# Value products of an attention kernel, issued in pairs of key tiles

**Profiler page.** The page is one execution under the profiler, slowest core; times in us unless marked ns, Lnnn a source line. Parts: engine busy times, 40 slices in busy tenths (PEclk is TensorE's granted clock), DMA queues, the critical chain, the costliest instruction groups (busy, mean ns, idle before and its releaser), DMA issues.

```text
span 532.6 us, 10080 instructions
## 1 busy us (share of the span) xinstructions
PE 485.5 (91%) x3534; PEld 355.5 (67%) x3534; DVE 279.2 (52%) x697; ACT 255.1 (48%) x415; POOL 217.7 (41%) x238
## 2 busy tenths in 40 slices
PE   6978999999998989899787999599999999999991
PEld 3432544565554655455436999599999999999980
DVE  4587568767888577778344438822323223232220
ACT  3320457764684556745762374144544445444420
POOL 6620102213520564164362753755354453255522
PEclk8985899999999999999997999799999999999996
DMA  8566156415250535259684143554444345454321
GB/s 280 176 180 195 35 147 180 146 60 121 73 149 5 160 100 149 76 170 376 198 292 99 22 94 88 149 91 74 76 71 75 76 69 121 140 90 88 62 32 20
DMA packets 40513, 63.98 MB, mean 120 GB/s; under 512 B 4612, under 2 KB 31436, under 8 KB 38896
## 3 DMA queue, kind: packets, MB, share of 16 engines
q1 hardware_dynamic: 31440, 48.87, 30.6%
q0 software_dynamic: 9024, 14.47, 15.5%
HBM read 44.05 MB, written 21.38 MB: 123 GB/s over the span
## 4 chain that ended last, share of the span: by engine, by line
PE 71%; DVE 13%; issue 5%; DMA 4%; POOL 2%; ACT 2%; SPq 1%; POOLq 0%; DVEq 0%; ACTq 0%
PE mx L920 26%; PE st L930 11%; PE mx L993 6%; PE pv L1037 5%; PE misc L972 4%; DVE row_max L1313 4%; PE st L1020 4%; PE misc L1059 2%; PE mx L997 2%; PE st L912 2%; PE misc L964 2%; PE st L1024 1%; PE misc L1071 1%; POOL routed_dram L757 1%; DMA arena<-wk 1%
## 5 line engine op out<-in xcount | busy, mean ns | idle before, releaser
L920 PE MATMUL mx<-arena 128*128 128x128 f32 x1248 | 155.6, 279 | 6.3 <-DVE arena L1223 6.3
L920 PEld LDWEIGHTS mx<-arena 128*128 128x128 f32 x1248 | 151.4, 195 | 8.8 <-DVE arena L1223 7.1
L1313 DVE TENSOR_REDUCE row_max<-mx 128x1 f32<-128x512 f32 (+3 forms) x176 | 108.0, 636 | 28.9 <-PE mx L997 27.5
L827 ACT ACTIVATE arena<-st 128x512 f32<-128x512 f32 (+1 forms) x176 | 92.7, 555 | 46.4 <-PE st L1024 44.0
L860 ACT ACTIVATE arena<-arena 128x2048 f32 x37 | 70.7, 1912 | 53.0 <-PE mx L920 53.0
L1229 DVE TENSOR_TENSOR arena<-arena,mx 128x512 f32<-128x512 f32 x39 | 26.8, 687 | 113.2 <-PE mx L920 113.2
L930 PE MATMUL st<-arena 128*128 x312 | 74.1, 380 | 1.6 <-DVE arena L1245 0.9
L993 PE MATMUL mx<-arena 96*128 96x128 bf16 (+3 forms) x256 | 68.5, 323 | 5.8 <-DVE row_max L1313 4.8
L694 POOL DMA_INDIRECT sum_dram<-arena x25 | 39.7, 1589 | 62.4 <-DVE arena L1245 58.6
L1020 PE MATMUL st<-arena 99*128 99x512 bf16 (+3 forms) x256 | 62.2, 302 | 0.5 <-ACT arena L827 0.3
L930 PEld LDWEIGHTS st<-arena 128*128 128x128 f32 x312 | 56.3, 190 | 8.1 <-issue 2.0
(11 more groups left out here) (191 smaller groups left out, 549.9 us busy)
## 6 DMA issues: line engine op xcount, KB each, us to landing
arena<-w SPq DMA_DIRECT2D x24, 512.0 KB, 8.0
split_dram<-arena SPq DMA_DIRECT2D x16, 384.0 KB, 2.6
arena<-split_dram SPq DMA_DIRECT2D x16, 384.0 KB, 5.1
arena<-routed_dram SPq DMA_DIRECT2D x39, 129.5 KB, 2.1
arena<-split_dram SPq DMA_DIRECT2D x16, 256.0 KB, 5.3
arena<-split_dram SPq DMA_DIRECT2D x16, 128.0 KB, 5.6
arena<-x SPq DMA_DIRECT2D x3, 512.0 KB, 8.6
arena<-wmod SPq DMA_DIRECT2D x3, 512.0 KB, 6.7
```

What stands on the lines that cost most here:

```text
L827: act.activation(probs[k][:, h0:h0 + nh, :], src, ACT.Exp).then_inc(exp_done, 1)
L920: ins = pe.matmul(bank[:, i * P:(i + 1) * P], up_w[k % 2][:, which, j, i * P:(i + 1) * P], xg_cols[:, j, :], start=(i == 0 and j == 0), st ...
L1313: dve.tensor_reduce(row_max[:, u % 2, i, h0:h0 + nh], mx[f % 2][:, 0:nh * w].rearrange("p (h s) -> p h s", h=nh), AX_X, ALU.max).then_inc( ...
```

**Starting point.**

| what | value |
|---|---|
| median of three runs | 534.85 us (532.57 to 537.26) |
| the profiled execution | 534.33 us, span 532.6 us |
| TensorE matmul (PE) busy | 485.5 us, 91% of the span |
| VectorE (DVE), ScalarE (ACT) busy | 279.2 us, 255.1 us |
| share of the chain that ended last: PE, DVE, ACT | 71%, 13%, 2% |
| value products (PE, pv, line 1037), 512 matmuls | 47.0 us busy |

**Reference program.**

```python
att = jnp.einsum('bhtd,bhsd->bhts', q, k) / jnp.sqrt(hd)
att = att + jnp.triu(jnp.full((T, T), neg), k=1)
w = jax.nn.softmax(att, axis=-1)
z = jnp.einsum('bhts,bhsd->bhtd', w, v)
```

**Patch.** The products of key tiles 0 and 1 are put at the place of tile 1, those of tiles 2 and 3 at the place of tile 3. The matmuls themselves and all other steps stay.

```diff
             for g in range(2):
-                for k in range(TT):
+                for k in (1, 3):
                     first, last = WHEN["value_sum"][g]
                     at = (g + (LAST_SLOT[k] + 1) / SLOTS) / 2 + first + (last - first) * k / (TT - 1)
-                    spread(s, (at, at), [("value_sum", 2 * s + g, k)])
+                    spread(s, (at, at), [("value_sum", 2 * s + g, k - 1), ("value_sum", 2 * s + g, k)])
```

**Forecast.** TensorE was taken to bound the attention: 6.5 us saved by 31 joins, less 2 to 3 us coming back, leaves some 4 us, so 531.0 us, range 527.5 to 535.5 us.

**Effect.** Change in run time: +1.2%.

The changed kernel is slower: 539.71 us (median of four runs, 538.40 to 542.53) beside 535.88 us (four runs, 532.57 to 537.26), a ratio of 1.0124 with a 95% interval of 1.0082 to 1.0166. The profiled execution took 538.40 us, its span is 536.7 us: 4.1 us more than that of before. Most of this arises in the attention: the first score fill starts at 59.12 us before and at 59.18 us now, the copy of the last group's `pv` by ScalarE at 276.13 and at 279.61 us, and what follows takes 0.6 us more.

The account below looks back on a forecast made before the run.

Parts of the forecast that it names:

- A join saves 0.21 us, 31 joins 6.5 us of TensorE's time: Value products in attention: joining neighbouring bursts drops one entry and exit, 0.21 us each; 31 joins save 6.5 us.
- TensorE sets the pace: Attention, 60 to 280 us: TensorE waits only 3.1 us for maxima, 0.3 us for exponentials, so trimming its stream shortens it.
- 2 to 3 us come back: Score and maximum fills come closer once tile 0's product moves; VectorE and ScalarE hold TensorE back, returning 2 to 3 us.
- Joining tiles 2 and 3 was counted in full: Joins of key tiles 2 and 3 counted at 0.21 us each, except the last pair, which was joined already.
- The strongest way to slower: In eight units, exponentials held for tile 0's product backlog ScalarE, stalling TensorE about 1.3 us each, ten in all: 538 us.
- A rival formed later: Formed after the prediction, no chance given: during the 1.64 us joined burst no score or maximum fills are made, starving VectorE and ScalarE.

**Why the prediction was wrong.**

Forecast was 531.0 us, 0.7% faster; measured was 1.24% slower (1.0082 to 1.0166). The main cause is that the bursts that were moved had stood in time in which TensorE would otherwise wait: the waits come out at the old place, and the burst is still to be done behind them. In the attention TensorE's waits went from 11.6 to 16.4 us. With key tile 0's products moved late but joined to nothing, the kernel took 541.36 us beside 534.36 (1.0137, 1.0038 to 1.0235); with those products done a second time at their old place in the changed kernel, some 15 us more of matmuls, it took 541.29 us, 1.6 us more than the changed kernel by the medians and 6.6 us more by the two traces.

- *A join saves 0.21 us, 31 joins 6.5 us of TensorE's time.* The size of a join was right and their number was not: four pairs stood back to back before, so there were 27, 27 x 0.21 = 5.7 us. The value products' own busy time fell by 6.1 us, from 47.0 to 40.9; TensorE's as a whole fell by 1.3 us only. The Trainium skill says, in "TensorEngine Tiling (Array Packing)", section "Key Properties": "Changing tiling mode (not just tile) drains the TensorE". The traces fit this, with a size: 6.1 us over 27 joins, about 0.2 us for each time that TensorE enters and leaves the products of 32 columns; that a drain is what takes the time, they do not show.
- *TensorE sets the pace, since it waits only 3.1 us for row maxima and 0.3 us for exponentials; so time taken out of its stream shortens the stretch.* This is the step that failed. The two waits named were not all of them: TensorE waited 11.6 us in that stretch, 8.9 us of it for VectorE. And a short wait in the trace says only that this order of the work leaves little waiting; it does not say that the releasers have slack. In one group looked at closely, taking out a burst worth 1.09 us moved the next work by 0.34 us only, the other 0.75 us came back as waiting, and the joint burst behind it took 0.85 us more than tile 1's had alone; by its end that group had made the loss up, and others, where a wait or a stretch at half clock came on top, took about 2 us more each. Over the attention the wait for row maxima went from 3.1 to 7.5 us. The Trainium skill's page "PSUM — Partial Sum Buffer", section "Engine vs sequencer instructions", says that matmuls start and complete in program order; the timelines agree, in that no later burst ever fills a wait ahead of it.
- *2 to 3 us come back, since fills stand closer and VectorE and ScalarE hold TensorE back more often.* The right mechanism, in one part, and far too small: some 6 us saved on the value products, and a kernel slower by 3.8 us (medians) to 6.6 us (0.0124 x 535.88), make some 10 to 13 us. Nor is it VectorE alone: with the maxima taken over half of the columns the change still cost 4.0 us by the medians (525.80 to 529.80) and 1.2% +- 0.9% by the ratios, as waits for a load, for GpSimd and for other copies stand beside them.
- *Joining tiles 2 and 3 was counted in full.* Alone it changed nothing: 534.64 us beside 534.48 (1.0010). In one group looked at, the two exponentials around the pair stood 2.95 us apart with and without the join; the burst taken from its place had covered the copy that the router's product waits for.
- *The strongest way to slower: the exponentials held for tile 0's late product.* The side came true, and by luck nearly the time (538 us beside 539.71); the reason did not. The exponentials were held, 14.7 us in eight waits. But with that hold alone, 12.2 us in eight waits and TensorE's order unchanged, the kernel took 535.28 us beside 534.37 (1.0019, 0.9984 to 1.0054).
- *A rival formed later, that the long joined burst starves the other engines.* Not needed for tile 0's move, which costs as much without a join. With tiles 0 and 1 joined early, at tile 0's place, the kernel was slower too, 538.27 us beside 534.36 (1.0083), which is what this rival forecast. In that trace the groups run level with those of before up to 173 us, and the place that tile 1's burst left shows a wait of 0.38 us for a maximum; but how much of that loss belongs to the long burst was not separated.

Open stays how the loss divides among the waits: they shift from one releaser to the next when one is relieved, and stretches at half clock add to them. Whether the hold costs more when tile 0's products come late, and why one group waits for a load, was not settled either.

**What to carry to other kernels.**

On an engine that works in order and is shown 91% busy, independent work is also what covers the latencies of the chains around it; before moving or bunching it, ask at each place that it leaves what the next instruction would then wait for, and who sets that time. A saving at the entry to a burst can be worth nothing where the burst stood on a wait, as with tiles 2 and 3 here. A cheap test is to put the work at the old place a second time: if that costs less than its own length, the place was waiting time.

**What the hardware showed that was not expected.**

In the attention TensorE's granted clock fell to half, its 1.2 GHz level, behind waits of little over 2 us. In the kernel before it did so from 223.9 us, after a wait of 2.32 us that ended at 222.4 us; in the changed kernel from 166.8 us, after one of 2.29 us:

```profile
166.02 0.39 PE L993 MATMUL mx<-arena 96*128 96x256 bf16 x2 [2.29 <-DVE row_max L1313]
```

```profile
150.00:166.80 16.80, 14.34 (x136) 7.97 (x135) 14.66 (x44) 12.33 (x30) 3.68 (x4) 1.00 0.33 87
166.80:170.20 3.40, 3.40 (x27) 2.63 (x26) 2.27 (x7) 2.04 (x3) 0.00 (x0) 0.51 0.02 5
170.20:180.00 9.80, 9.80 (x69) 4.89 (x68) 5.80 (x16) 4.32 (x8) 0.00 (x0) 1.00 0.00 0
```

(Stretch and length in us; busy us of PE, PEld, DVE, ACT and POOL; granted clock; DMA share; GB/s.) The two traces of before and after have one such stretch each in the attention, of 3.4 us, and the same mean granted clock, 0.951, so the 4.1 us between them are not the clock's. The traces with tile 0 moved alone and with the early join have three each in the attention, and lose more there. So a wait of a couple of microseconds that a new order opens can be paid a second time in slow matmuls: the group with the fall in the changed kernel took 2.0 us more than before, though its wait grew by 0.7 us only. Not every such wait had a fall behind it: one of 1.59 us that ended at 163.6 us in the kernel before had none. Nor had every fall such a wait ahead: with tile 0 moved alone the clock also fell at 261.6 us, where the last waits before were of 0.69 and 0.45 us.
